# Packed small tables, ids and constants, and three look-ups ahead of the products, in an embedding and pair-interaction tower on one core

## The diff under test

The six small tables are laid out on the host as one array `hot` of 128 partitions (1,000 rows padded to 1,024) and loaded with one transfer a block; before, each was loaded by itself to 125 partitions. Their ids are broadcast to 128 partitions, into row slots not yet used by the gathers, and no longer into `z` and `w1_sb`. The ids of the gathers are laid out on the host by partition. Identity, ones and row numbers become one array `consts`, loaded on ScalarE's queue. The first weights are issued after all six tables; the load of `w1` loses its wait. All three look-ups stand ahead of tile 0 on TensorE, and the transposes stand two tiles ahead of each block throughout (before: four from block 8 on).

```diff
-HP = HOT_ROWS // HC
+ID_SLOTS = [0, 1, 2, 8, 9, 10]
-def lead(k):
-    return 2 if k < 8 else 4
+LEAD = 2
-PE_AHEAD[0] += [("look_up", 0), ("look_up", 1)]
-PE_AHEAD[2] += [("look_up", 2)]
+PE_AHEAD[0] += [("look_up", 0), ("look_up", 1), ("look_up", 2)]
 for _k in range(HOT_BLOCKS, NK):
-    PE_AHEAD[FIRST[_k] - lead(_k)].append(("transpose", _k))
+    PE_AHEAD[FIRST[_k] - LEAD].append(("transpose", _k))
...
-        hot_table = [h1[:, n, :] for n in range(4)] + [w1_sb[:, n, :] for n in range(2)]
-        hot_id = [z[:, n, :].bitcast(i32) for n in range(4)] + [w1_sb[:, 2 + n, :].bitcast(i32) for n in range(2)]
+        hot_tables_sb = [h1[:, 0:2, :], h1[:, 2:4, :], h2[:]]
+        hot_id = [rows[:, s, :, :, :].rearrange("p t a d -> p (t a d)").bitcast(i32) for s in ID_SLOTS]
...
-            def load_table(n):
-                sp.dma_start(hot_id[n][0:HP, :], hot_ids[n:n + 1, :].broadcast_to([HP, B])).then_inc(hot_ids_in[n], 16)
-                sp.dma_start(hot_table[n][0:HP, :],
-                             tables[order[n]].rearrange("(p c) d -> p (c d)", c=HC)).then_inc(table_in[n], 16)
+            def load_ids(n):
+                sp.dma_start(hot_id[n], hot_ids[n:n + 1, :].broadcast_to([P, B])).then_inc(hot_ids_in[n], 16)
+            def load_tables(k):
+                sp.dma_start(hot_tables_sb[k], hot[:, 2 * k:2 * k + 2, :]).then_inc(tables_in[k], 16)
...
-            for n in range(4):
-                load_table(n)
-            load_weights(0)
-            for n in range(4, HOT):
-                load_table(n)
-            load_weights(1)
-            sp.dma_start(ident_sb[:], ident).then_inc(consts_in, 16)
-            sp.dma_start(ones_sb[:], ones).then_inc(consts_in, 16)
+            for k in range(HOT_BLOCKS):
+                load_ids(2 * k)
+                if k == 0:
+                    load_tables(k)
+                load_ids(2 * k + 1)
+                if k > 0:
+                    load_tables(k)
+            for n in range(2):
+                load_weights(n)
...
-            sp.wait_ge(hot_used, HC * HOT_BLOCKS)
             sp.dma_start(w1_sb[:], w1.rearrange("(q p) n -> p q n", p=P)).then_inc(mlp_in, 16)
...
+                if k % ROW_SLOTS in ID_SLOTS and k < HOT_BLOCKS + ROW_SLOTS:
+                    pool.wait_ge(hot_one_done, 2 * HC * (ID_SLOTS.index(k % ROW_SLOTS) // 2 + 1))
...
-            act.dma_start(idx[:], ids.rearrange("(t p) f -> p t f", p=P)).then_inc(ids_in, 16)
-            act.dma_start(hot_row_sb[:], hot_row).then_inc(hot_row_in, 16)
+            act.dma_start(idx[:], ids).then_inc(ids_in, 16)
+            act.dma_start(consts_sb[:], consts).then_inc(consts_in, 16)
...
-                        nc.vector.tensor_scalar(hot_one[0:HP, at % 4, side, :], hot_id[2 * k + side][0:HP, :],
+                        nc.vector.tensor_scalar(hot_one[:, at % 4, side, :], hot_id[2 * k + side],
...
-                                                hot_table[n][0:HP, c * D:(c + 1) * D],
-                                                hot_one[0:HP, at % 4, side, :], start=c == 0, stop=c == HC - 1)
+                                                hot_tables_sb[k][:, side, c * D:(c + 1) * D],
+                                                hot_one[:, at % 4, side, :], start=c == 0, stop=c == HC - 1)
```

More of the change, by code:

```diff
@@ L84, with tower @@
 for _k in range(HOT_BLOCKS, NK):
-    PE_AHEAD[FIRST[_k] - lead(_k)].append(("transpose", _k))
-    ACT_AHEAD[FIRST[_k] - lead(_k)].append(("whole", _k))
+    PE_AHEAD[FIRST[_k] - LEAD].append(("transpose", _k))
+    ACT_AHEAD[FIRST[_k] - LEAD].append(("whole", _k))
     if _k % 2 == 1:
-        ACT_AHEAD[FIRST[_k] - lead(_k)].append(("mixed", _k // 2))
+        ACT_AHEAD[FIRST[_k] - LEAD].append(("mixed", _k // 2))
 for _q, _m in enumerate(BANK_FULL):
     ACT_AHEAD[_m + 1].append(("bank", _q))
-def tower(nc, order, ids, hot_ids, hot_row, tables, kp, w1, b1, w2, b2, w3, dense_t, ident, ones, dense_sel, out):
+def tower(nc, order, ids, hot_ids, hot, tables, kp, w1, b1, w2, b2, w3, dense_t, consts, dense_sel, out):
     f32, i32 = mybir.dt.float32, mybir.dt.int32
@@ L107, in tower @@
         rows = sb("rows", [P, ROW_SLOTS, BT, 2, D])
-        ident_sb = sb("ident_sb", [P, P])
-        ones_sb = sb("ones_sb", [P, 2 * GROUP])
+        consts_sb = sb("consts_sb", [P, P + 2 * GROUP + HC])
         dense_sel_sb = sb("dense_sel_sb", [DENSE, GROUPS, GROUP])
@@ L124, in tower @@
         y = sb("y", [1, B])
-        hot_row_sb = sb("hot_row_sb", [P, HC])
-        hot_table = [h1[:, n, :] for n in range(4)] + [w1_sb[:, n, :] for n in range(2)]
-        hot_id = [z[:, n, :].bitcast(i32) for n in range(4)] + [w1_sb[:, 2 + n, :].bitcast(i32) for n in range(2)]
+        ident_sb, ones_sb = consts_sb[:, 0:P], consts_sb[:, P:P + 2 * GROUP]
+        hot_row_sb = consts_sb[:, P + 2 * GROUP:]
+        hot_tables_sb = [h1[:, 0:2, :], h1[:, 2:4, :], h2[:]]
+        hot_id = [rows[:, s, :, :, :].rearrange("p t a d -> p (t a d)").bitcast(i32) for s in ID_SLOTS]
         hot_one = prod[:, 4:8, :, :]
@@ L139, in tower @@
         ids_in = sem("ids_in")
-        hot_row_in = sem("hot_row_in")
         consts_in = sem("consts_in")
+        dense_in = sem("dense_in")
         mlp_in = sem("mlp_in")
@@ L145, in tower @@
         hot_ids_in = [sem(f"hot_ids_in_{n}") for n in range(HOT)]
-        table_in = [sem(f"table_in_{n}") for n in range(HOT)]
+        tables_in = [sem(f"tables_in_{k}") for k in range(HOT_BLOCKS)]
         y_zero = sem("y_zero")
@@ L180, in load_weights @@
                              kp[:, first * P:stop * P]).then_inc(weights_in[n], 16)
-            for n in range(4):
-                load_table(n)
-            load_weights(0)
-            for n in range(4, HOT):
-                load_table(n)
-            load_weights(1)
-            sp.dma_start(ident_sb[:], ident).then_inc(consts_in, 16)
-            sp.dma_start(ones_sb[:], ones).then_inc(consts_in, 16)
-            sp.dma_start(dense_sel_sb[:], dense_sel).then_inc(consts_in, 16)
-            sp.dma_start(dense_sb[:], dense_t).then_inc(consts_in, 16)
+            for k in range(HOT_BLOCKS):
[7 more added lines that the diff above has]
+                load_weights(n)
+            sp.dma_start(dense_sel_sb[:], dense_sel).then_inc(dense_in, 16)
+            sp.dma_start(dense_sb[:], dense_t).then_inc(dense_in, 16)
             for n in range(2, len(CHUNKS) - 1):
                 load_weights(n)
-            sp.wait_ge(hot_used, HC * HOT_BLOCKS)
             sp.dma_start(w1_sb[:], w1.rearrange("(q p) n -> p q n", p=P)).then_inc(mlp_in, 16)
@@ L276, in look_up @@
                         if at == 0 and side == 0:
-                            dve.wait_ge(hot_row_in, 16)
+                            dve.wait_ge(consts_in, 16)
                         if c == 0:
                             dve.wait_ge(hot_ids_in[2 * k + side], 16)
-                        nc.vector.tensor_scalar(hot_one[0:HP, at % 4, side, :], hot_id[2 * k + side][0:HP, :],
-                                                hot_row_sb[0:HP, c:c + 1], None,
+                        nc.vector.tensor_scalar(hot_one[:, at % 4, side, :], hot_id[2 * k + side],
+                                                hot_row_sb[:, c:c + 1], None,
                                                 ALU.is_equal).then_inc(hot_one_done, 1)
@@ L310, in look_up @@
                     for side in range(2):
-                        n = 2 * k + side
-                        if c == 0:
-                            pe.wait_ge(table_in[n], 16)
+                        if c == 0 and side == 0:
+                            pe.wait_ge(tables_in[k], 16)
                         pe.wait_ge(hot_one_done, 2 * at + side + 1)
                         last = nc.tensor.matmul(whole_bank(k)[side * D:(side + 1) * D, :],
-                                                hot_table[n][0:HP, c * D:(c + 1) * D],
-                                                hot_one[0:HP, at % 4, side, :], start=c == 0, stop=c == HC - 1)
+                                                hot_tables_sb[k][:, side, c * D:(c + 1) * D],
+                                                hot_one[:, at % 4, side, :], start=c == 0, stop=c == HC - 1)
                     last.then_inc(hot_used, 1)
@@ L321, in transpose_fields @@
                 if k == HOT_BLOCKS:
-                    pe.wait_ge(consts_in, 4 * 16)
+                    pe.wait_ge(consts_in, 16)
                 pe.wait_ge(gathered[k], 2 * BT * 16)
@@ L327, in transpose_fields @@
                                                rows[:, k % ROW_SLOTS, t, :, :].rearrange("p a d -> p (a d)"),
-                                               ident_sb[:])
+                                               ident_sb)
                 last.then_inc(turned, 1)
@@ L355, in sum_units @@
                     if u == BANK_UNITS * (BANKS - 1):
+                        pe.wait_ge(dense_in, 2 * 16)
                         for q in range(GROUPS):
@@ L459 @@
```

(15 more changed lines are left out.)

## The program it belongs to

```python
e = jnp.stack([tbl_0[ids[:, 0]], ..., tbl_31[ids[:, 31]]], axis=1)      # 512 x 32 x 64
row, col = np.triu_indices(32, k=1)
z = jnp.einsum('bni,oni,bno->bn', e[:, row], kernel, e[:, col])         # 512 x 496
h = jnp.concatenate([z, dense_ctx], axis=1)
h = jnp.maximum(h @ W_top1 + b_top1, 0.0)                               # 512 x 512
h = jnp.maximum(h @ W_top2 + b_top2, 0.0)                               # 512 x 256
y = h @ W_top3
```

## The kernel as it stood

| what | value |
| --- | --- |
| median of 3 runs (lowest to highest) | 250.57 us (250.47 to 250.65) |
| the profiled execution: its own time, its span | 250.84 us, 249.0 us |
| busy: TensorE, VectorE, ScalarE, GpSimd | 233.5, 165.3, 36.1, 100.9 us |
| products, line 341: 496 matmuls | 119.9 us busy |
| sums, line 360: 496 matmuls | 59.9 us busy |
| ids `idx`, from issue to landing | 6.7 us |
| row numbers `hot_row_sb`, from issue to landing | 6.8 us |
| gathers, from issue to landing (median of 104) | 2.4 us |

### One profiled run, no edit

The page is one execution under the profiler, slowest core; times in us unless marked ns, Lnnn a source line. Parts: engine busy times, 40 slices in busy tenths (PEclk is TensorE's granted clock), DMA queues, the critical chain, the costliest instruction groups (busy, mean ns, idle before and its releaser), DMA issues.

```text
span 249.0 us, 2990 instructions
## 1 busy us (share of the span) xinstructions
PE 233.5 (94%) x1200; PEld 81.8 (33%) x1200; DVE 165.3 (66%) x185; ACT 36.1 (15%) x53; POOL 100.9 (41%) x108
## 2 busy tenths in 40 slices
PE   0399888999999999999999999999999999999996
PEld 0023223333333333333333433333333333333441
DVE  0459565977777677879788777888778688860000
ACT  2000222440040014000400101300000400000133
POOL 0678777777777777777777300000000000000000
PEclk9999999999999999999999999999999999999999
DMA  2445999994111111111111000000000000000000
GB/s 64 161 140 175 246 326 388 388 336 126 29 26 26 29 26 26 29 26 26 27 29 26 18 3 0 0 0 3 0 0 3 0 0 0 3 0 0 0 1 0
DMA packets 9863, 16.85 MB, mean 68 GB/s; under 512 B 3325, under 2 KB 3981, under 8 KB 9850
## 3 DMA queue, kind: packets, MB, share of 16 engines
q1 hardware_dynamic: 5850, 13.18, 15.6%
q0 software_dynamic: 3328, 3.41, 6.3%
q10 hardware_dynamic: 672, 0.07, 0.2%
HBM read 16.65 MB, written 0.00 MB: 67 GB/s over the span
## 4 chain that ended last, share of the span: by engine, by line
PE 85%; DMA 7%; SPq 7%; ACT 0%; issue 0%
PE u_ps L341 46%; PE z_ps L360 23%; DMA w_sb<-in_tbl 7%; PE u_ps L368 6%; SPq L173 3%; SPq L174 3%; PE t_ps L326 3%; PE t_ps L315 3%; PE u_ps L400 3%; PE t_ps L406 1%; PE z_ps L357 0%; ACT e_pair L230 0%; ACT y L264 0%; SPq L179 0%
## 5 line engine op out<-in xcount | busy, mean ns | idle before, releaser
L302 DVE TENSOR_TENSOR prod<-u_ps,e_pair 128x1024 f32<-128x1024 f32 x112 | 130.1, 1217 | 35.0 <-PE u_ps L341 32.0
L341 PE MATMUL u_ps<-e_pair,w 64*128 64x512 f32 x496 | 119.9, 605 | 0.8 <-ACT e_pair L230 0.8
L212 POOL DMA_INDIRECT rows<-in_tbl,idx x104 | 100.7, 968 | 38.6 <-issue 31.4
L341 PEld LDWEIGHTS u_ps<-e_pair,w 64*128 64x128 f32 x496 | 46.3, 186 | 66.0 <-issue 43.1
L360 PE MATMUL z_ps<-prod,ones_sb 128*32 128x512 f32 x496 | 59.9, 599 | 0.1
L315 PE MATMUL u_ps<-prod,h 125*64 125x512 f32 x64 | 18.9, 712 | 10.7 <-DVE prod L280 8.7
L360 PEld LDWEIGHTS z_ps<-prod,ones_sb 128*32 128x32 f32 x496 | 13.0, 109 | 42.3 <-issue 23.3
L230 ACT COPY e_pair<-t_ps 128x512 f32<-128x512 f32 x14 | 8.2, 585 | 122.2 <-PE t_ps L326 113.3
L280 DVE TENSOR_SCALAR prod<-z,hot_row_sb 125x512 f32<-125x512 int32 x32 | 14.0, 496 | 12.4 <-DMA hot_row_sb<-in_hot_row 7.2
L368 PE MATMUL u_ps<-z,w_sb 128*128 128x512 f32 x32 | 14.3, 599 | 0.0
L315 PEld LDWEIGHTS u_ps<-prod,h 125*64 125x64 f32 x64 | 5.4, 162 | 23.3 <-DMA h<-in_tbl 12.4
(11 more groups left out here) (20 smaller groups left out, 28.2 us busy)
## 6 DMA issues: line engine op xcount, KB each, us to landing
w<-in_kp SPq DMA_DIRECT2D x15, 512.0 KB, 17.2
rows<-in_tbl,idx POOLq DMA_INDIRECT x104, 2.4
w_sb<-in_w SPq DMA_DIRECT2D x1, 1024.0 KB
z<-in_hot_ids SPq DMA_DIRECT2D x4, 250.0 KB
h<-in_tbl SPq DMA_DIRECT2D x4, 250.0 KB
w<-in_kp SPq DMA_DIRECT2D x2, 256.0 KB, 14.0
w_sb<-in_w SPq DMA_DIRECT2D x1, 512.0 KB
w_sb<-in_hot_ids SPq DMA_DIRECT2D x2, 250.0 KB
```

The costliest lines, as they stand in the source:

```text
L212: nc.gpsimd.indirect_dma_start(out=rows[:, k % ROW_SLOTS, t, c % 2, :], out_offset=None, in_=tables[order[c]], in_offset=bass.IndirectOffs ...
L302: nc.vector.tensor_tensor(made, have, e_pair[:, j:j + 1, :].broadcast_to([P, 2, B]), ALU.mult).then_inc(prod_done, 1)
L341: last = nc.tensor.matmul(u_ps[:, m % U_SLOTS, side, :], w[own, m, :], e_pair[own, c // 2, :], start=True, stop=True)
```

## Measured

New time over old: 0.9633, so faster.

The changed kernel takes 241.78 us (median of 4 runs, 241.18 to 242.38) against 250.52 us for the kernel before (4 runs, 250.26 to 250.65): a ratio of 0.9633, with a 95% interval of 0.9599 to 0.9666. The profiled execution took 242.0 us, with a span of 240.1 us; the span of before was 249.0 us.

A forecast was written before the change was run, and what follows sets the result against it. TensorE limits from 42 us; before that, the last small table's landing (34.27 us). Look-ups from 6.5 us, 6 us slow plus 18.2 us, then about 2 us of tiles: first block at 32.5 us, 9.6 us earlier; 240.7 us (238.3 to 243.4).

The forecast's parts named there:

- Few DMA engines carried the old transfers: Small-table loads: transfers over 125 partitions use few of the 16 engines, over 128 all; first megabyte then under 3 us.
- The look-ups' start and end: TensorE's look-ups begin at about 6.5 us, never wait for a table again, and end near 30.7 us.
- slow pace at the start: First 6 us of look-ups on TensorE do 19 of 96 instructions; the other 77 take 18.2 us.
- What bounded the kernel before: Ahead of the first gathered block (42.16 us): last small table lands at 34.27 us, its look-up takes 7.1 us.
- Two tiles exposed behind the look-ups: Tiles 0 and 1, until now hidden in the wait, come behind the look-ups and cost about 2 us.
- The gathers are there in time: Tightest is block 7, with 9 us of slack; earlier ids add two or three, so nearly all gain is kept.
- The way to the other side: Tables land as late as before, first two tiles stand exposed behind the look-ups: 252.7 us; chance of slower 0.03.

## Review

### Why the prediction was right

The prediction gave 240.7 us (238.3 to 243.4), and 241.78 us were measured. **The main cause of the gain is that the small tables and their ids go to 128 partitions and not 125.** With that alone done to the old kernel it took 242.44 us (250.68 us for the kernel before, measured beside it); with that alone undone in the new kernel it took 255.41 us.

- **Few DMA engines carried the old transfers: right, and shown.** The prediction read from a DMA share of 0.41 and 0.60 that transfers over 125 partitions use few of the 16 engines. With 125, 126, 127 and 128 partitions the changed kernel took 255.41, 242.79, 351.59 and 241.78 us. Without the gathers' part the DMA share was 0.31 with 125 partitions (5 of 16 engines) and 0.07 with 127 (1 of 16), and the rates were 112 and 24 GB/s, about 23 GB/s an engine. The traces also hold the updates of the semaphore on which a transfer reports its landing: 16 with 128 partitions, and 6, 15 and 2 with 125, 126 and 127, where the first comes ahead of the data; that leaves 5, 14 and 1. 5 and 14 are the largest numbers up to 16 that divide 125 and 126, and 127 is prime. The Trainium skill, "DMA: Bandwidth & Descriptors", in the section "Why a DMA increments its semaphore by 16 and not by 1", states just this rule for the outermost sizes on both sides of a transfer, with 127 partitions on one engine as an example; these runs agree with it.
- **The look-ups' start and end: right within 1.2 us.** They were forecast to begin at 6.5 us and to end at 30.7 us, with the first gathered block turned at 32.5 us. They began at 7.65 us, ended at 30.79 us, and the block was turned at 32.64 us. The start was 1.15 us late because VectorE's first comparison waits until 6.99 us for 100 KB of constants, and the first table lands at 6.81 us; with the 4 KB of row numbers loaded by themselves and each table in a transfer of its own (the run with 128 partitions alone) it began at 6.49 us. The lost time came back in the look-ups, which took 23.1 us instead of the 24.2 forecast: their slow pace at the start was put at 6 us and lasted 3.95 us (7.65 to 11.60). Two errors cancelled, so it is in part luck that the block was met within 0.2 us. The terms of the forecast also add up to 32.7 us and 241.1 us; the 32.5 and 240.7 us that it gives have no term for the difference.
- **What bounded the kernel before: wrong.** The prediction told the wait as that for the last small table, landing at 34.27 us, as the chain of waits has it (16.78 us for one transfer). TensorE's own waits show only 0.9 us for that table. By the windows TensorE was idle for 13.2 us ahead of the first transposes before, and for 7.65 us after. The difference is 5.5 us: 3.1 us are at the start (8.7 and 2.0 us waited for the first comparison and a table, against 7.65), and 2.4 us are the last table and two copies of ScalarE. The other 4.0 us of the 9.5 us gained are busy time (29.0 us before, 25.0 us after, for the same look-ups and first products): before, look-up matmuls ran two sides in 1.7 us until 18.71 us, after only until 11.60 us, and two sides in 0.86 us from there on. An estimate from these rows: at the slow pace TensorE was busy for 8.0 us before and for 3.95 us after, and at twice the pace each would be half as long, so the longer slow stretch took about 2 us of the 4.0; the rest was not resolved. The run in which only the first block went back to 125 partitions shows that an early landing of the later tables is not enough: its look-ups ran steadily from 16.99 us, 9.34 us later, and it took 251.13 us, 9.35 us longer, although the other four tables came over 128 partitions. Late tables behind the first block cost time too once TensorE has nothing else to do: with all tables on 125 partitions in the new kernel the last ones landed at 35.09 us and TensorE stood idle for 5.3 us. The forecast of the time came out right because it was built from the new start and the length of the look-ups, not from the old wait.
- **Two tiles exposed behind the look-ups: right.** The products of tiles 0 and 1, which stood ahead of the third look-up before, were forecast to cost 2 us behind it; they took 1.9 us on TensorE there. Their order brought nothing that could be measured: with 128 partitions and the old order the kernel took 242.44 us.
- **The gathers are there in time: right.** The forecast was that the slack of the tightest block, block 7 (9 us before), would hold nearly all of the gain. TensorE waits for none. Block 7 has 2.3 us left: its last gather was issued 2.7 us earlier than before, its transposes 9.5 us earlier.
- **The way to the other side** was that the tables stay late while the first two tiles lie exposed, 252.7 us. The kernel with packing and new order on 125 partitions did just that, at 255.41 us; the missing 2.7 us are mostly a third look-up of 9.00 us instead of 6.87, at a granted clock of 0.60 on average for its first 4.86 us, after 5.3 us of idleness.

The cause of the gain is settled by the runs; how it divides between the earlier start and the shorter slow stretch is only estimated, and the shorter lead, the constants and the order were not tried one by one.

### What to carry to other kernels

Look at the DMA share and the rate while a transfer is awaited: here a share well under 1 with work queued (0.31 without the gathers' part) was the sign that few engines carried it, and padding the partitions (125 to 128 here, with 24 rows of zeros) was worth 8.2 us of 250.7 alone, where repacking on 125 partitions lost 4.7 us. In a chain of waits, the length of the last transfer is not what its lateness costs; read how long the consuming engine was idle for it (0.9 us here, not 16.78), and look for what made that engine start late.

### What was not expected of the hardware

- One partition more can be far worse: 351.59 us with 127 partitions, 242.79 us with 126.
- A transfer on 5 engines took longer when wide transfers were issued behind it on the same queue; this was seen twice. The second row of ids, with the same transfers ahead, was in use from 16.45 us when 128-partition transfers followed, and from 12.75 us when 125-partition transfers followed; and in the old kernel with the third block's four transfers widened, the table ahead of them took 16.62 us to land, against 13.39 us before. The cause was not tested.
- At the start TensorE's matmuls took up to 1117 ns, against a median of 592, while the granted clock reads 1.00. In the new kernel on 125 partitions it reads 0.50, the lower of its two levels (1.2 GHz), from 36 to 38 us, after 5.3 us of idleness; 8 look-up matmuls stand in those 2 us, as many as from 16 to 18 us in the kernel before, where the clock reads 1.00. The Trainium skill, "TensorE: Matmul & The Clock Gate", Part 1, says that the clock is throttled unless activity has released it; the paces of both kernels agree with that, and the column of the first microseconds does not show it.
